# Narrower value products: only the columns of the heads in a piece

## What was changed

The first piece still writes all 136 columns, with zeros where no key of the piece falls. The second to the fifth piece take 51, 34, 51 and 34 columns: those of the heads that have keys in the piece (heads 1 to 3, 3 and 4, 4 to 6, and 6 and 7 of the half). The weights, their number and the order stay.

```diff
                 for n, (lo, hi) in enumerate(PACKS):
-                    last = mm(o_bank[:, group * c:group * (c + 1)], pTs[0:hi - lo, c, n, :],
-                              vpack[b][0:hi - lo, c, n, :], start=n == 0, stop=n == len(PACKS) - 1)
+                    first, end = (0, HPC) if n == 0 else (lo // KEYS, -(-hi // KEYS))
+                    at = slice(first * (HD + 1), end * (HD + 1))
+                    last = mm(o_bank[:, group * c + at.start:group * c + at.stop], pTs[0:hi - lo, c, n, :],
+                              vpack[b][0:hi - lo, c, n, at], start=n == 0, stop=n == len(PACKS) - 1)
                 last.then_inc(s["pv_done"], 1)
```

## The program it belongs to

```python
attn = softmax(einsum('bhqd,bhkd->bhqk', q, k))      # 77 keys, 16 heads
o = einsum('bhqk,bhkd->bhqd', attn, v)               # the value products
x = x + o.transpose(0, 2, 1, 3).reshape(b, s1, c) @ out_w.T + out_b
...
h = gelu(xf @ w1[e] + b1[e]); y = h @ w2[e] + b2[e]  # the two best experts of a token
```

## Baseline

| what | value |
|---|---|
| time, median of 3 runs (lowest to highest) | 530.69 us (530.2 to 532.33) |
| the profiled execution's own time | 531.17 us |
| its span | 529.3 us |
| TensorE busy, matmuls and weight loads | 443.0 us and 396.8 us |
| VectorE busy | 267.5 us |
| ScalarE busy, GpSimd busy | 152.2 us, 167.7 us |
| value products (L511), 320 matmul instructions | 42.1 us, 281 ns each |
| their weight loads, 320 | 39.6 us, 190 ns each |

### Its profile

The page is one execution under the profiler, slowest core; times in us unless marked ns, Lnnn a source line. Parts: engine busy times, 40 slices in busy tenths (PEclk is TensorE's granted clock), DMA queues, the critical chain, the costliest instruction groups (busy, mean ns, idle before and its releaser), DMA issues.

```text
span 529.3 us, 10429 instructions
## 1 busy us (share of the span) xinstructions
PE 443.0 (84%) x2927; PEld 396.8 (75%) x2928; DVE 267.5 (51%) x862; ACT 152.2 (29%) x452; POOL 167.7 (32%) x187
## 2 busy tenths in 40 slices
PE   3257999999999730299999999999999999999980
PEld 1145888878888520289889999999999899989960
DVE  5878889999996553033233333333333333323330
ACT  1107776776687220011111011111111101111010
POOL 2411011343333332114243443334433343333321
PEclk9859999999999965599999999999999999999995
DMA  6609970201211011365576666676566656666215
GB/s 164 169 9 181 351 257 22 41 22 21 42 41 42 21 41 25 112 214 152 155 204 204 203 178 188 195 195 158 158 188 194 198 138 173 188 196 176 52 21 168
DMA packets 58040, 72.19 MB, mean 136 GB/s; under 512 B 25335, under 2 KB 46225, under 8 KB 57841
## 3 DMA queue, kind: packets, MB, share of 16 engines
q1 hardware_dynamic: 49504, 61.64, 38.4%
q0 software_dynamic: 8512, 10.26, 11.0%
HBM read 62.12 MB, written 11.85 MB: 140 GB/s over the span
## 4 chain that ended last, share of the span: by engine, by line
PE 51%; DVE 22%; DMA 14%; issue 6%; POOL 2%; SPq 1%; POOLq 1%; ACT 0%; DVEq 0%
PE bank L639 21%; PE bank L651 20%; DMA xg<-xn_rows,gidx 7%; DMA acc_rows<-ys,sidx 3%; DVE low L779 3%; DMA slot_table<-entry,slots 3%; PE bank L511 2%; PE bank L525 2%; PE bank L625 2%; PE bank L487 2%; DVE xn L713 1%; DMA sinw<-in 1%; DVE bst L702 1%; POOL slot_table L295 1%; DVE qc L747 1%
## 5 line engine op out<-in xcount | busy, mean ns | idle before, releaser
L639 PEld LDWEIGHTS bank<-xgTs,w1b 128*128 128x128 f32 x1248 | 147.5, 194 | 4.2 <-issue 2.3
L639 PE MATMUL bank<-xgTs,w1b 128*128 128x128 f32 x1248 | 147.9, 277 | 1.8 <-issue 1.1
L651 PE MATMUL bank<-w2s,hTs 128*128 x624 | 141.7, 380 | 1.0 <-ACT hTs L454 1.0
L651 PEld LDWEIGHTS bank<-w2s,hTs 128*128 128x128 f32 x624 | 115.5, 190 | 15.7 <-issue 1.4
L454 ACT ACTIVATE hTs<-hbT 128x512 f32<-128x512 f32 x78 | 45.0, 622 | 268.8 <-PE bank L651 237.4
L355 POOL DMA_INDIRECT acc_rows<-ys,sidx x39 | 62.0, 1589 | 134.6 <-DVE gs L1122 134.6
L1107 DVE TENSOR_TENSOR hbT<-bank,b1s 128x512 f32<-128x512 f32 x78 | 53.7, 692 | 71.4 <-PE bank L639 65.5
L1114 DVE TENSOR_TENSOR yb<-bank,b2s 128x256 f32<-128x256 f32 x39 | 16.6, 425 | 107.1 <-PE bank L651 107.1
L402 ACT ACTIVATE probs<-bank,low 128x77 f32<-128x77 f32 x256 | 59.8, 349 | 1.8 <-DVE low L779 1.4
L348 POOL DMA_INDIRECT xg<-xn_rows,gidx x39 | 39.0, 1001 | 31.6 <-POOL gidx L345 30.3
L295 POOL DMA_INDIRECT slot_table<-entry,slots x32 | 32.0, 1001 | 46.1 <-DVE slots L910 35.9
(11 more groups left out here) (131 smaller groups left out, 380.3 us busy)
## 6 DMA issues: line engine op xcount, KB each, us to landing
w1b<-in SPq DMA_DIRECT2D x39, 1024.0 KB, 5.5
w2s<-in SPq DMA_DIRECT2D x8, 1024.0 KB, 12.1
acc_rows<-xall SPq DMA_DIRECT2D x8, 256.0 KB
xn_rows<-xn SPq DMA_DIRECT2D x8, 256.0 KB
xall<-in SPq DMA_DIRECT2D x1, 1536.0 KB, 8.7
b2s<-in SPq DMA_DIRECT2D x1, 1024.0 KB, 11.3
table<-slot_table SPq DMA_DIRECT2D x39, 1.0 KB
xg<-xn_rows,gidx POOLq DMA_INDIRECT x39
```

The costliest lines, as they stand in the source:

```text
L639: last = mm(hT_banks[j // 4][:, (j % 4) * P:(j % 4 + 1) * P], w1b[:, place, k, j * P:(j + 1) * P], xgTs[:, k, :], start=k == 0, stop=k == ...
L651: last = mm(y_bank[:, 0:D], hTs[:, j, :], w2s[:, bass.ds(KF * e + j, 1), :].rearrange("p a d -> p (a d)"), start=j == 0, stop=j == KF - 1)
```

## A guess before measuring

The prediction took VectorE to bound the middle of the attention stage, value products only its edges, and TensorE and the gathers the expert stage. 530.7 us less 1.3 us (11 groups x 0.12 us) gave 529.4 us, between 526.8 and 532.2.

## Timing with the edit

Slower: a run takes 0.83% more time than it did.

The changed kernel takes 535.57 us (median of 6 runs, 534.63 to 536.93), the kernel before 530.92 us (median of 6): ratio 1.0083, 95% interval 1.0062 to 1.0104. It is slower by 4.65 us. The profiled execution took 535.99 us; its span of 534.1 us is 4.8 us longer than before.

A forecast was written before the change was run, and what follows sets the result against it.

The forecast's parts named there:

- What a narrow product saves: Attention stage: 116 ns falls to 101 ns per narrow product, 0.12 us a group, 3.8 us over 32 groups.
- What of it reaches the end: Attention stage's edges, about 48 to 76 and 160 to 180 us: 1.3 us gained; the rest falls into slack behind VectorE.
- the eleven groups on the chain: Value products on the chain of waits: 2.4% of 529.3 us, 12.7 us, about 11 groups of 1.16 us, each saving 0.12 us.
- The step that failed: Behind the value products: the expert stage, 299 us, was claimed untouched and to start about 1.3 us earlier.
- The slower way that the prediction named: Expert stage: shifted start makes one more gather late, adding 5.8 us, 535.2 us; slower by over 0.5% had chance 0.10.

The follow-up runs named there:

- the shortened wait: Changed kernel, all products narrow, with two gate operations of VectorE moved behind the mask's steps in the last pair; 534.1 us against 530.66 us, ratio 1.0074.

## Review

### Why the prediction was wrong

- **What a narrow product saves.** It was said that the weight load keeps most of the price, 101 of 116 ns for each instruction, taken from the 8-column gate product. Measured: the ten instructions of a group, two wide and eight narrow, took 1.04 us instead of 1.16 us. The price held for a group that stands alone. Why so much of it stays was argued from the weight load and not tried.
- **What of it reaches the end.** It was said that only products on the chain of waits count, before 76 us and after 160 us, since VectorE is the limit between, and that 1.3 us would come through. Measured: the changed kernel is 0.48 us ahead at 76 us already, 0.54 us at 160 us, so the middle indeed adds next to nothing, and 0.70 us at 175.7 us. By then nine of the eleven groups on the chain are done, for which the forecast comes to 1.1 us. The place was right and the size too large: two groups in a row took 2.17 us instead of 2.32 us near 162 us, 0.15 us less and not 0.24 us, and the six score products behind them took 1.38 us instead of 1.30 us. The trace shows where: when a wide product follows narrow ones, the next begins 199 ns behind its start instead of 116 to 118 ns.
- **The step that failed: everything behind the products was left at its old duration.** The sum moved the expert stage to an earlier start and left it, and the steps ahead of it, at their old length; a change of the clock was put at nothing without a reason. But the last pair of tiles is where TensorE begins to wait for VectorE, and there the narrow products changed the granted clock: it fell to half at 175.1 us instead of 189.4 us. The six TensorE pieces that follow on the chain of waits, the last value products (2.44 to 4.18 us), the turns (transposes), the output projection (1.99 to 3.78 us) and the gate product among them, took 5.83 us longer together. That outweighs 0.70 us of gain and is the main cause of the measured 4.65 us.
- **How that is shown.** With the last pair alone wide again and the other seven narrow the ratio to the kernel before was 1.0005 (0.9978 to 1.0033), and the clock held to 188.3 us. With the last pair alone narrow it was 1.0068 (1.0027 to 1.0109), and the clock fell at 179.7 us. With all products narrow and 1.46 us of matmuls that nobody reads put into TensorE's wait it was 1.0003 (0.9972 to 1.0034), and the clock held to 187.4 us.
- **Rivals that fell.** A start of the tail at a worse instant: the loss came with the wait ending at 175.4, 176.0 and 178.1 us, and stayed away at 176.1, 176.2 and 176.4 us. One unlucky execution: all six of the changed kernel show a mean clock of 0.918 to 0.921, and all 41 of the kernel before beside the experiments 0.931 to 0.939. A longer wait: wide products kept the clock through 1.66 us, narrow ones lost it with a wait of 1.16 us (ratio 1.0074, 1.0041 to 1.0106).
- **The slower way that the prediction named** was one more late gather in the expert stage, at 535.2 us. The time came out close to that, but by another way: the gathers' share of the chain fell from 6.9% to 5.0%.
- **What stays open.** What it is in the narrow products that lets the clock fall was not separated; they cut the columns and the time alike. Four groups are narrow in the last pair, two ahead of the wait and two behind it, and these were not tried apart. In the changed kernel the clock fell at 175.1 us, before the two behind began (at 176.6 us), so there the two ahead were enough. With only the last pair narrow the loss may be missing in two of ten executions (534.1 us both, mean clock 0.930 and 0.932), and what decides that is not known. From the last pair's slot numbers to the first gather the changed kernel's trace is 1.36 us longer and from there to the end 1.68 us shorter, for which no cause is shown. The two waits for scattered rows took 13.50 us in the kernel before (5.83 and 7.67), 14.88 us (6.24 and 8.64) in the changed kernel, and 15.30 us (6.05 and 9.25) with the last pair wide and the clock up, so they do not follow the clock.

### What to carry to other kernels

Before work is taken off TensorE, look at the stretch where it stops being busy and read the granted clock there in small windows: here columns of zeros, of no use to the result, kept the full clock through a wait, and without them the matmuls behind took nearly twice as long (1.99 to 3.78 us for the output projection). Here 0.1 us saved in each of four groups of products was paid with 5.8 us. Two ways out took the loss away here, the full form in the last pair of tiles and other work put into the wait; neither was measurably faster than the kernel before.

### What was not expected of the hardware

- The clock fell although TensorE was busy on both sides of the wait, and in two runs after the wait had ended: with only the last pair narrow at 179.7 us, 1.6 us behind it, and with the shortened wait at 177.1 us, 1.1 us behind it. (The Trainium skill, "TensorE: Matmul & The Clock Gate", section "A second HAM failure mode: psum-queue depth-cycling", tells of a kernel in which TensorE was idle for short times between groups of matmuls, often enough that its clock went down and up again. The falls here, each at a wait of 1.16 to 1.47 us, agree that no long idle time is needed; that it takes many of them is not seen here.)
- The difference between holding and losing it was small. The two groups of products of the last pair ahead of the wait differed by 0.12 us each in duration (1.16 against 1.04 us for the one on the chain of waits), and of ten executions with only the last pair narrow two showed the higher mean clock (0.930 and 0.932) and were the two fastest, at 534.1 us.
- A product of 34 or 51 columns costs nearly what one of 136 costs. A group of ten instructions, each with its own fp32 weight load, took 1.04 us with eight of them narrow and 1.16 us with none; with the two wide ones at 116 ns still, that is an estimate of 101 ns for a narrow one.
- The saving was partly taken back by what stood behind: where wide products followed narrow ones, the second wide one began 199 ns after the first instead of 116 to 118 ns. In the kernel before the same 199 ns stands behind the 8-column gate product.
